# Scatters of routed rows placed beside wide products, in a fused two-layer kernel

## The diff under test

The scatters get three semaphores in turn, so up to three are in flight. In the first phase, GpSimd no longer sends a block's rows as soon as it can, but waits ahead of each of eleven places in a step for a semaphore of TensorE, and then sends a fixed number (`room`). The semaphore is that of the narrow products just ahead of a row of wide products. In the step with `j == 2` the first three places are left out. That sends 439 scatters in the first phase, and 73 are left for the second, one to every second tile.

On TensorE, the shared expert's down products are no longer put between the narrow products of `pairs` and `solved`, but run as one row between them; `to_output(j, 0)` moves ahead of `route_turn` and of the projections 2 and 3, and `to_output(j, 1)` ahead of a product of the shared expert.

```diff
+    UNDER = 3
-        s_scat = [sem(f"s_scat{n}") for n in range(2)]
+        s_scat = [sem(f"s_scat{n}") for n in range(UNDER)]
         # pairs() and solved(): the argument `beside`, and its next(beside, None), are gone
                 if C:
                     from_state(j, 0)
                 if Bs:
-                    pairs(b_, 0, down)
-                if C:
-                    solved(j, 0, down)
-                if Bs:
-                    pairs(b_, 1, down)
+                    pairs(b_, 0)
                 for _ in down:
                     pass
+                if C:
+                    solved(j, 0)
+                if Bs:
+                    pairs(b_, 1)
                 if Ps:
                     attention(p, 0)
                     attention(p, 1)
...
                 if Bs:
                     pairs(b_, 3)
+                if C:
+                    to_output(j, 0)
                 if Ps:
                     route_turn(p, 1)
                 if A:
                     project(a, 2)
-                if C:
-                    to_output(j, 0)
-                if A:
                     project(a, 3)
...
                 if C:
                     to_state(j, 1)
+                    to_output(j, 1)
                 if Ps:
                     shared_up(p, "SU", 1, 0)
-                if C:
-                    to_output(j, 1)
...
+            def landed(n):
+                if n >= 0:
+                    pool.wait_ge(s_scat[n % UNDER], 16 * (n // UNDER + 1))
+
             def send_rows(i, c, k):
-                if c == 0 and k == 0:
-                    pool.wait_ge(s_idx, i + 1)
-                sent = (NC * i + c) * TOPK + k
-                before_it = sent - 1 if sent % 3 else sent - 2
-                if before_it >= 0:
-                    pool.wait_ge(s_scat[before_it % 2], 16 * (before_it // 2 + 1))
                 nc.gpsimd.indirect_dma_start(
                     xs[int(i >= FIRST)][:, :], bass.IndirectOffsetOnAxis(idx[:, i % NR, c, k:k + 1], 0),
-                    xn_r[:, i % NR, c, :], None).then_inc(s_scat[sent % 2], 16)
+                    xn_r[:, i % NR, c, :], None).then_inc(s_scat[((NC * i + c) * TOPK + k) % UNDER], 16)
+
+            def wide_products(j):
+                yield s_ap, min(NC * (j + 1) + 1, CHUNKS), 3
+                yield s_ap, min(NC * (j + 1) + 2, CHUNKS), 3
+                yield s_pu, NC * j + 1, 3
+                yield s_qs, NC * j + 2, 5
+                yield s_tr, NC * j + 2, 1
+                yield s_pu, NC * j + 2, 5
+                yield s_qs, NC * j + 3, 4
+                yield s_tr, NC * j + 3, 1
+                yield s_pu, NC * j + 3, 2
+                yield s_qs, NC * j + 4, 3
+                yield s_tr, NC * j + 4, 2
...
-            BESIDE = 3
-            EVERY = NTH[0] // (BESIDE * NC * TOPK)
-            for i in range(NB - BESIDE):
-                for c in range(NC):
-                    for k in range(TOPK):
+            rows = [(i, c, k) for i in range(NB) for c in range(NC) for k in range(TOPK)]
+            sent = 0
+            for j in range(2, NB):
+                for w, (products, begun, room) in enumerate(wide_products(j)):
+                    if j == 2 and w < 3:
+                        continue
+                    pool.wait_ge(products, begun)
+                    for _ in range(room):
+                        i, c, k = rows[sent]
+                        if c == 0 and k == 0:
+                            pool.wait_ge(s_idx, i + 1)
+                        landed(sent - UNDER)
                         send_rows(i, c, k)
+                        sent += 1
+
+            left = len(rows) - sent
+            every = NTH[0] // left
             for t in range(NT):
                 store_tile(t)
-                n = t // EVERY
-                if t % EVERY == EVERY - 1 and n < BESIDE * NC * TOPK:
-                    send_rows(NB - BESIDE + n // (NC * TOPK), n // TOPK % NC, n % TOPK)
+                if t % every == every - 1 and sent < len(rows):
+                    i, c, k = rows[sent]
+                    if c == 0 and k == 0:
+                        pool.wait_ge(s_idx, i + 1)
+                    landed(sent - UNDER)
+                    landed(sent - (1 if sent % 3 else 2))
+                    send_rows(i, c, k)
+                    sent += 1
```

More of the change, by code:

```diff
@@ L405, in scattered @@
         def scattered(engine, n):
-            for m in range(2):
-                engine.wait_ge(s_scat[m], 16 * ((n + 1 - m) // 2))
+            for m in range(UNDER):
+                engine.wait_ge(s_scat[m], 16 * ((n + UNDER - 1 - m) // UNDER))
         block = ctx.enter_context(nc.Block())
@@ L445, in turn_rows, with pairs @@
                     done(last, bank)
-            def pairs(i, c, beside=None):
+            def pairs(i, c):
                 pe.wait_ge(s_kne, 2 * (i + 1))
@@ L458, in pairs @@
                                                  start=True, stop=True)
-                    if beside:
-                        next(beside, None)
                 last.then_inc(s_ap, 1)
@@ L480, in from_state, with solved @@
                 last.then_inc(s_qs, 1)
-            def solved(j, c, beside=None):
+            def solved(j, c):
                 n = NC * j + c
@@ L490, in solved @@
                                          r_sb[quad(q), u * HD:(u + 1) * HD], start=True, stop=True)
-                    if beside and u % 2:
-                        next(beside, None)
                 last.then_inc(s_tr, 1)
```

## The program it belongs to

```python
x = x + _L0_attn_ref(_layernorm(x), ...)     # delta rule
x = x + _L0_ffn_ref(_layernorm(x), ...)      # 8 of 32 experts, and a shared one
x = x + _L1_attn_ref(_layernorm(x), ...)     # scan
x = x + _L1_ffn_ref(_layernorm(x), ...)      # quantized product
# the delta rule, for each position:
v_new = (v_t - jnp.einsum('bhd,bhdm->bhm', k_t, S)) * b_t[..., None]
S = S + jnp.einsum('bhd,bhm->bhdm', k_t, v_new)
o_t = jnp.einsum('bhd,bhdm->bhm', q_t, S)
# the experts:
topk_idx, topk_w = _gate(x, gate_w, gate_bias)
final = (gathered * topk_w[:, :, None]).sum(1)
return final.reshape(orig_shape) + shared
```

## Baseline

| | before |
|---|---|
| median of 3 runs | 3354.5 us (3334.94 to 3370.26) |
| profiled execution: time / span | 3353.26 us / 3351.5 us |
| busy PE / DVE / ACT / POOL | 80% / 64% / 48% / 33% |
| mean granted TensorE clock | 0.856 |
| scatters `scr_xs<-xn_r,idx`, POOL L1046 | 512, 531.7 us busy, mean 1038 ns |
| transposes `oT<-o` (DVE L1698, one in a step) start at | 228.09, 319.59, 418.75, 514.56, ... 1635.77 us |
| first scatter starts at | 337.86 us |
| DVE busy in 900 to 1000 us | 85.11 us |

### Profiler output for the unedited kernel

The page is one execution under the profiler, slowest core; times in us unless marked ns, Lnnn a source line. Parts: engine busy times, 40 slices in busy tenths (PEclk is TensorE's granted clock), DMA queues, the critical chain, the costliest instruction groups (busy, mean ns, idle before and its releaser), DMA issues. The chain is left out here.

```text
span 3351.5 us, 110095 instructions
## 1 busy us (share of the span) xinstructions
PE 2678.0 (80%) x45968; PEld 1950.7 (58%) x45968; DVE 2128.4 (64%) x5160; ACT 1597.0 (48%) x2896; POOL 1104.8 (33%) x1092
## 2 busy tenths in 40 slices
PE   4578888888888887887787888788888898988765
PEld 2355555555555554555566677676777676666443
DVE  4878898778788887977443212121223487777996
ACT  5455554445544454443133434444444666666442
POOL 0000423333333233332315565565665333332000
PEclk8778899878788887877688999998999999999877
DMA  2000112221111121131136777777778766764531
GB/s 67 8 10 17 63 64 71 64 65 67 58 67 63 63 68 49 63 111 57 57 109 218 231 229 230 226 238 220 220 230 324 270 238 217 270 221 165 213 109 26
DMA packets 191585, 448.66 MB, mean 134 GB/s; under 512 B 34034, under 2 KB 83700, under 8 KB 182772
## 3 DMA queue, kind: packets, MB, share of 16 engines
q1 hardware_dynamic: 129652, 284.26, 26.7%
q0 software_dynamic: 52224, 148.97, 11.7%
q10 hardware_dynamic: 9216, 8.39, 0.8%
HBM read 266.07 MB, written 175.42 MB: 132 GB/s over the span
## 5 line engine op out<-in xcount | busy, mean ns | idle before, releaser
L1046 POOL DMA_INDIRECT scr_xs<-xn_r,idx x512 | 531.7, 1038 | 1249.2 <-DVE idx L1800 592.9
L1056 POOL DMA_INDIRECT scr_ys<-y,idx_t x576 | 572.9, 995 | 755.8 <-issue 520.8
L715 PE MATMUL ps<-xT,wr 128*128 128x256 f32 (+1 forms) x2560 | 601.5, 381 | 133.4 <-issue 128.8
L2033 DVE TENSOR_TENSOR h<-sg,ps 128x256 f32<-128x256 f32 x320 | 125.2, 393 | 738.9 <-ACT sg L1310 462.2
L715 PEld LDWEIGHTS ps<-xT,wr 128*128 128x128 f32 x2560 | 460.1, 202 | 204.9 <-issue 155.2
L723 PE MATMUL ps<-wr,h 128*128 128x256 f32 x1152 | 322.1, 400 | 60.7 <-ACT y L1318 60.0
L1318 ACT ACTIVATE y<-ps,of_row 128x256 f32<-128x256 f32 x576 | 246.1, 476 | 188.2 <-remote 85.8
L1310 ACT ACTIVATE sg<-ps 128x256 f32<-128x256 f32 x320 | 117.1, 366 | 357.0 <-remote 156.0
L723 PEld LDWEIGHTS ps<-wr,h 128*128 128x128 f32 x1152 | 225.4, 202 | 98.3 <-issue 68.1
L530 PE MATMUL ps<-sq,w_proj 128*128 128x512 f32 x512 | 279.7, 688 | 2.7 <-ACT raw L1152 1.5
L1658 DVE TENSOR_TENSOR tu<-tu,tmp 128x60 f32<-128x60 f32 (+14 forms) x480 | 242.6, 506 | 16.5
(11 more groups left out here) (268 smaller groups left out, 4365.8 us busy)
## 6 DMA issues: line engine op xcount, KB each, us to landing
wr<-in_wexp SPq DMA_DIRECT2D x224, 384.0 KB
xt<-scr_xs SPq DMA_DIRECT2D x256, 280.0 KB
yg<-scr_ys SPq DMA_DIRECT2D x64, 1024.0 KB
scr_ys<-y,idx_t POOLq DMA_INDIRECT x576
scr_xs<-zeros SPq DMA_DIRECT2D x64, 140.0 KB
xt<-scr_xs SPq DMA_DIRECT2D x64, 140.0 KB
x_in<-in_x SPq DMA_DIRECT2D x64, 128.0 KB
x_res<-in_x SPq DMA_DIRECT2D x64, 128.0 KB, 2.6
```

The lines of the kernel that those rows point to most:

```text
L715: last = pe.matmul(ps[:, bank, half * TILE:half * TILE + wide], wr[:, w % NW, at:at + EI], xT2[:, t % NH, k, 0:wide], start=k == 0, stop=k ...
L1046: nc.gpsimd.indirect_dma_start(xs[int(i >= FIRST)][:, :], bass.IndirectOffsetOnAxis(idx[:, i % NR, c, k:k + 1], 0), xn_r[:, i % NR, c, :], ...
L1056: nc.gpsimd.indirect_dma_start(ys[int(t >= NTH[0])][:, :], bass.IndirectOffsetOnAxis(idx_t[:, t % NRT, r:r + 1], 0), y2[:, t % NY, r, :], ...
```

## Forecast, written ahead of the run

VectorE was taken to bound first-phase steps, waiting at the seam for TensorE's narrow products. 4 us from faster narrow products plus 1.5 us from undivided pair products, 5.5 us in 14 steps, gave 77 us: 3278 us, between 3230 and 3335 us.

## On the chip

Faster: a run takes 2.6% less time than it did.

The changed kernel took 3261.02 us (median of 10, 3247.35 to 3272.75) beside 3351.18 us for the kernel before (median of 10): 0.974 of it, with a 95% interval of 0.9706 to 0.9774. It is 90 us faster.

What follows compares the result with a forecast made beforehand.

Steps and rivals of the forecast that it cites:

- narrow products starve beside scatters, and VectorE pays for it, for the most part at the seam of two steps: First phase: scatters in flight slow TensorE's narrow products, about 13 us per step; VectorE waits mainly at the seam.
- The term for this: First phase: faster narrow products shorten VectorE's waits at the seam by about 4 us in each of 14 steps.
- the sixteen steps end near 1636 us: First phase: the sixteen steps in which the change acts were taken to end near 1636 us.
- 1.5 us a step from pair products that are no longer divided by the shared expert's products: First phase: VectorE gets undivided first pair products earlier, saving 1.5 us of its 4.7 us wait, in each of 14 steps.
- nothing from the expert tiles: Expert tiles: 73 instead of 96 scatters left beside GpSimd's stores; every second tile still gets one at first, so nothing counted.
- The two wrong terms: 1.5 us in each of 14 steps from undivided pair products, and nothing counted for fewer scatters in the expert tiles.
- The reverse that the prediction named: First phase: longer narrow rows starve by themselves, some 3 us more at 14 seams, about 3397 us; slower given 0.05.
- most of the 13 us of TensorE per step should go: First phase: scatters moved into rows of wide products, so most of about 13 us TensorE loses per step should go.
- The largest term of the 13 us, 7.8 us in the products from the state: First phase: 512 products from the state take 7.2 plus 1.4 us before scatters, 10.6 plus 5.8 with them: 7.8 more.

## Afterwards

### Why the prediction was right, and where its terms were off

The kernel became 90 us faster (3351 to 3261 us, 0.974 of before, interval 0.9706 to 0.9774), where 77 us and 3278 us were forecast.

**The main cause** is that fewer scatters hold up TensorE's rows of narrow products in the first phase. With only the scatters changed, and TensorE's order as before, the kernel took 0.9731 of before (0.9651 to 0.981), the whole gain within the interval. With only TensorE's order changed it took 1.0026 (0.9991 to 1.0062). The traces show the hold-ups one by one, as pauses of over 0.3 us between two products of the same narrow row. Leaving aside the places where a block of instructions ends (the last section tells of those), they came to 61.0 us between 520 and 1500 us before, 53.1 us with the order alone, 28.1 us with the scatters alone and 18.2 us with the whole change. All of these had a scatter issued in the 3 us before them: with none so near there was no such pause in 5962 pairs of successive products before, nor in 11560 after. Wide rows had none at all there (869 pairs before, 996 after).

When the waits for the eleven places were taken out of the changed kernel, so that up to three scatters are in flight at any time, such pauses came to 174 us and the kernel took 3730 us, 1.107 of before. There TensorE got 72 products to the output done in about 40 us, in a burst of 32 scatters.

The scatters were moved only in part. GpSimd spent 143 of 323 us of their issue in those 980 us while TensorE was in narrow rows before, and 58 of 341 us after. Whether spreading the scatters over the step, without regard to TensorE's rows, would gain the same was not tried.

**Right: narrow products starve beside scatters, and VectorE pays for it, for the most part at the seam of two steps.** Between 520 and 1500 us, VectorE's waits for the state and for the solved products fell from 56.4 us (37.9 + 18.5) to 18.3 us (13.3 + 5.0). Not all of it lay at the seam: some 13 us of the fall are waits for the state in the middle of a step, where the prediction saw no gap. The term for this was 4 us in each of 14 steps; up to the first store of an expert tile the kernel became 55.6 us shorter, 4.0 us for each of 14 steps. (The prediction lets the sixteen steps end near 1636 us; that is the fifteenth transpose of the row, and the sixteenth starts at 1711.5 us.)

**Wrong: 1.5 us a step from pair products that are no longer divided by the shared expert's products.** VectorE's wait for them was 53.4 us before and 56.4 us after in that stretch, 5.7 and 5.6 us a step, and the order alone gained nothing. The step of the argument that failed: VectorE gets the first pair products sooner, but then reaches the second ones sooner too, and these come behind the down products and the solved ones. Only the wait's place could change, and the traces show that it did: before, 46.6 us (6.3 us of them put down to no engine by the profile) stood ahead of the first pair products of a block and 9.4 us ahead of the second, after the change 22.2 and 31.8 us, and with the scatters alone changed 45.5 and 13.6 us. Nor did this wait come from the scatters: in the 106 us before the first scatter (230 to 336 us) it was already 9.3 us. The new order also brought a wait for the shared expert, 12.8 us where there had been none.

**Wrong: nothing from the expert tiles.** The prediction saw that 73 instead of 96 scatters are left between the stores there, and counted zero because the first tiles still get one to every second tile. That is so: from tile 1 to tile 145 it took 575 us before and 576 us after. But the next 46 tiles have none any more. The 81 stores that had 23 scatters among them took 165.6 us before and 137.3 us after, 28 us or 1.23 us a scatter, about what GpSimd needs for one (0.96 us and 0.30 us up to the next). With the 23 scatters put back into the changed kernel the same stores took 166.0 us, and the time from the first store to the first combination was 839 us, beside 807 to 820 us in five traces without them. GpSimd's queue is on the path of those tiles; the term was to be 23 times 1.23 us.

The two wrong terms, 21 us too many and 28 us too few, nearly cancelled. That the total came so close is luck to that extent: of 77 us forecast for the first phase, 55.6 us came.

**The reverse that the prediction named did happen, but cost nothing.** Narrow rows without wide products between them do starve by themselves: the products to the output waited 27.0 us for issue before and 42.5 us after, between 520 and 1500 us. With them put back behind wide products the wait fell (from 39.3 to 15.7 us), the one of the products from the state rose (from 19.8 to 43.5 us), and the time stayed the same (0.9691 beside 0.9695 of before). The prediction put this cost at the seam; VectorE's waits for the state and the solved products there do not show it.

**Too strong: most of the 13 us of TensorE per step should go.** For a step's narrow products, busy time and waits for issue together, scaled from 520 to 1500 us by their counts, came to 51.9 us before, 45.5 us with the scatters alone changed and 49.7 us with the whole change. The largest term of the 13 us, 7.8 us in the products from the state, was put down to scatters by comparing two short windows; with the scatters alone changed these products went only from 12.8 to 11.9 us for 512. The pauses with a scatter fell from 6.5 to 1.8 us a step with the whole change, while those at the end of a block of instructions, which need no scatter, rose from 4.0 to 8.7 us. What counted was which pauses VectorE had to wait for, not TensorE's sum.

Left open: whether placed scatters would need three in flight. Placed with one or two was not tried.

### What to carry to other kernels

Where an engine runs rows of many short instructions, look at which DMAs run beside them: waits for "issue" that cluster where a burst of small packets runs are the sign, and moving the burst beside a few long instructions cost these nothing here. Three scatters in flight went with a gain where they had places, and cost 382 us up to the first store where they had none. When work moves away from a queue, count what that queue paces everywhere it is left, not only where the work arrives.

### What the runs showed of the hardware

A scatter in flight breaks up a narrow row. In the kernel before, with scatters issued at 992.55 and 993.81 us:

```profile
991.31 1.60 PE L474 MATMUL ps<-s_sb,nq 32*32 32x32 f32 x103
993.14 0.32 PE L474 MATMUL ps<-s_sb,nq 32*32 32x32 f32 x3 [0.22 <-issue]
993.85 0.34 PE L474 MATMUL ps<-s_sb,nq 32*32 32x32 f32 x4 [0.39 <-issue]
994.57 0.33 PE L474 MATMUL ps<-s_sb,nq 32*32 32x32 f32 x5 [0.39 <-issue]
995.31 0.45 PE L474 MATMUL ps<-s_sb,nq 32*32 32x32 f32 x13 [0.41 <-issue]
```

Such pauses last 0.44 us on average before, at most 0.52 us; without the places and with three in flight they last 1.0 us, up to 2.6 us, and there wide rows pause too (19 of 41 pairs near a scatter, 22.0 us). What TensorE lacks in them stays open.

| kernel | with a scatter near, inside a block | at the end of a block |
|---|---|---|
| before | 140, 61.0 us | 35, 38.0 us |
| order of TensorE alone | 124, 53.1 us | 48, 60.4 us |
| scatters alone | 55, 28.1 us | 43, 50.9 us |
| changed | 40, 18.2 us | 62, 87.3 us |

The change traded the first kind for the second, which came with the longer rows of TensorE's new order. Such a row of the changed kernel, the products to the output of chunk 0 behind 128 pair products, with the scatters last at 905.14 us and next at 917.40 us:

```profile
913.04 0.73 PE L511 MATMUL ps<-u_sb,pt 32*32 32x16 f32 x61
915.97 1.14 PE L511 MATMUL ps<-u_sb,pt 32*32 32x16 f32 x67 [2.20 <-issue]
```

Not expected: how steep it is. Scatters unplaced with one or two in flight left the first phase at 1742.7 us; unplaced with three in flight it took 2124.6 us.
